# Block-sparse attention with a gated feed-forward: other PSUM slots for the score pass during the value projection, and another place for two loads

**Profile.** The page is one execution under the profiler, slowest core; times in us unless marked ns, Lnnn a source line. Parts: engine busy times, 40 slices in busy tenths (PEclk is TensorE's granted clock), DMA queues, the critical chain, the costliest instruction groups (busy, mean ns, idle before and its releaser), DMA issues.

```text
span 5844.6 us, 57371 instructions; the slowest of 8 cores (5800.5 to 5844.6 us)
## 1 busy us (share of the span) xinstructions
PE 3156.1 (54%) x11513; PEld 1108.2 (19%) x11513; DVE 2488.3 (43%) x5263; ACT 1712.3 (29%) x2627; POOL 286.8 (5%) x301
## 2 busy tenths in 40 slices
PE   1121203333343343776776776776777777678676
PEld 0021101111111111222122122122122122122122
DVE  3431213344434321752652652752652653643553
ACT  2300000000000001354354354354355255245245
POOL 0000010000000000000000000000000000000000
PEclk9965557766676776797787688788788688679688
DMA  2244001111121121111011011010010110100101
GB/s 60 62 78 90 1 6 47 47 40 41 38 51 43 46 49 31 21 24 21 17 28 21 17 28 20 17 28 19 19 28 18 20 28 13 25 19 19 22 19 22
DMA packets 516779, 181.70 MB, mean 31 GB/s; under 512 B 494282, under 2 KB 495474, under 8 KB 516274
## 3 DMA queue, kind: packets, MB, share of 16 engines
q1 hardware_dynamic: 482386, 130.46, 9.8%
q0 software_dynamic: 34080, 47.56, 4.3%
HBM read 142.23 MB, written 39.34 MB: 31 GB/s over the span
## 4 chain that ended last, share of the span: by engine, by line
PE 35%; DVE 21%; DMA 17%; ACT 14%; issue 10%; DVEq 1%; ACTq 1%; POOL 0%; SPq 0%; POOLq 0%
PE pS L847 9%; DVE bm L773 8%; ACT aT L862 7%; PE pA L762 7%; PE pO L815 7%; PE pA L1004 4%; PE pA L516 3%; DMA fW<-wT_r 3%; PE pA L1065 3%; DMA fW<-wT_k 2%; ACT stage L943 2%; DMA nb<-norm_all 2%; DVE fA L501 2%; DMA fW<-wT_v 1%; DVE bis_ge L409 1%
## 5 line engine op out<-in xcount | busy, mean ns | idle before, releaser
L773 DVE TENSOR_REDUCE bm<-pA 128x16 f32<-128x512 f32 x1728 | 1195.4, 692 | 764.8 <-PE pA L762 625.8
L862 ACT ACTIVATE aT<-pS 128x1024 bf16<-128x1024 f32 x1024 | 1049.7, 1025 | 764.7 <-PE pS L847 724.1
L762 PE MATMUL pA<-ktp,qtp 64*128 64x512 bf16 x1728 | 710.5, 422 | 400.0 <-ACT aT L862 115.1
L815 PE MATMUL pO<-aT,vtm 128*65 128x512 bf16 x2048 | 699.5, 427 | 311.6 <-ACT aT L862 310.8
L847 PE MATMUL pS<-rhsc,lhsc 128*128 128x512 bf16 x2048 | 712.4, 436 | 0.1
L516 PE MATMUL pA<-fA,fW 128*128 128x512 bf16 x1536 | 412.0, 420 | 281.3 <-DMA fW<-wT_r 73.6
L417 PE MATMUL pB<-bis_cnt,ones 128*128 128x32 f32 x116 | 35.2, 397 | 683.2 <-DVE bis_cnt L413 683.2
L815 PEld LDWEIGHTS pO<-aT,vtm 128*65 128x65 bf16 x2048 | 233.3, 122 | 647.1 <-issue 499.7
L762 PEld LDWEIGHTS pA<-ktp,qtp 64*128 64x128 bf16 x1728 | 158.8, 95 | 996.7 <-issue 992.0
L773 DVE TENSOR_REDUCE bm<-pO 128x16 f32<-128x512 f32 x320 | 221.3, 692 | 147.0 <-PE pO L762 115.6
L1065 PE MATMUL pA<-xnT,wsl_v 128*128 128x512 bf16 x512 | 177.7, 510 | 180.1 <-DMA out<-stage 131.3
(11 more groups left out here) (150 smaller groups left out, 2549.0 us busy)
## 6 DMA issues: line engine op xcount, KB each, us to landing
xtile<-x SPq DMA_DIRECT2D x64, 512.0 KB
fW<-wT_r SPq DMA_DIRECT2D x64, 256.0 KB
fW<-wT_k SPq DMA_DIRECT2D x64, 256.0 KB
fW<-wT_v SPq DMA_DIRECT2D x64, 256.0 KB
out<-stage SPq DMA_DIRECT2D x32, 512.0 KB
rhsc<-qtp POOLq DMA_DIRECT2D x32, 256.0 KB, 3.5
lhsc<-ktp POOLq DMA_DIRECT2D x32, 256.0 KB, 2.9
bx<-bsm_dram POOLq DMA_DIRECT2D x32, 256.0 KB, 7.5
```

What stands on the lines that cost most here:

```text
L762: e.matmul(pap, qtp[p0:p0 + 64, ts0 + t * 128:ts0 + (t + 1) * 128], ktp[p0:p0 + 64, ts0 + kq * 512:ts0 + (kq + 1) * 512], start=True, stop ...
L773: e.tensor_reduce(bmp[:, kq * 16:(kq + 1) * 16], pap.rearrange("p (k e) -> p k e", e=32), axis=AX.X, op=ALU.max))
L815: e.matmul(pO[0:65, sl * 512:(sl + 1) * 512], vtm[:, (sq * 16 + k) * 130 + hip * 65: (sq * 16 + k) * 130 + hip * 65 + 65], aT[bpar][:, sl ...
L862: e.activation(aT[bpar][:, :], pS[bpar][:, :], AF.Exp, scale=0.125))
```

**Timings so far.**

| what | value |
|---|---|
| time, median of 2 (5849.52 to 5852.84) | 5851.18 us |
| profiled execution: its time | 5846.13 us |
| profiled execution: span of its slowest core | 5844.6 us |
| spans of the eight cores | 5800.5 to 5844.6 us |
| granted TensorE clock, mean of a core | 0.759 to 0.77 of full |
| TensorE busy | 3156.1 us (54%) |
| VectorE busy | 2488.3 us (43%) |
| ScalarE busy | 1712.3 us (29%) |
| VectorE reductions L773 from `pA` | 1728, 692 ns each |
| VectorE reductions L773 from `pO` | 320, 692 ns each |
| one stretch of transposes and units (25.00 us): VectorE busy | 20.32 us |

**Reference program.**

```python
xn = _layernorm(x, axis=-1)
x = x + attn(xn, Wq, bq, Wk, bk, Wv, bv) + ffn(xn, W_r, W_k, W_v, mu_r, mu_k)

# attn, for each of 16 heads (64 channels), in blocks of 32 rows:
low = einsum('bnd,bmd->bnm', Qb.mean(2), Kb.mean(2)) * SCALE      # 64 x 64 block scores
row_max = low.max(-1); norm = low - row_max + 5000 * band
hi_mask = norm >= (1024th largest of norm)                        # blocks computed in full
hi = einsum('bnqd,bnkd->bnqk', Qs, Ks) * SCALE                    # the chosen blocks
max_vals = row maximum of hi over the chosen blocks
hi_out, hi_norm = sums of exp(hi - max_vals) @ Vs, and of the exp
low_attn = exp(low - row_max - 10000 * hi_mask) * BLK             # the other blocks, by their means
den = hi_norm * hi_corr + low_norm * low_corr + 1e-06
out = (hi_out * hi_corr + low_out * low_corr) / den

# ffn: r = sigmoid(xr @ W_r.T); k = relu(xk @ W_k.T)**2; out = r * (k @ W_v.T)
```

**Change tried.** In the value projection's stretches the score units use slots 2 and 3 (`pO`) alone; in the transposes' stretches they rotate over all four as before, in the chunks over slots 0 and 1 as before. And the loads of the slices of `x` and `part_sc` are issued at the start of a head's chunk loop, no longer in `finish`; each of the two buffers keeps its waits.

```diff
-            def emit_phaseA_half(p, hip, sq, u, wide=False):
+            def emit_phaseA_half(p, hip, sq, u, slots=(0, 1)):
...
-                nsl = 4 if wide else 2
-                sl4 = u % nsl
+                sl4 = slots[u % len(slots)]
                 pap = [pA[:, 0:512], pA[:, 512:1024],
                        pO[:, 0:512], pO[:, 512:1024]][sl4]
...
-            def finish(b, par, stg, h, sq, nac_ep):
+            def emit_xf_load(p, hip, sq, par):
+                h = 2 * p + hip
                 r.wait("sync", "sGC", state["ngp_add"][par])
-                nld = r.emit("sync", lambda e, h=h, sq=sq, par=par: e.dma_start(
+                r.emit("sync", lambda e, h=h, sq=sq, par=par: e.dma_start(
                     xtile[par].ap().rearrange("p (i d) -> p i d", i=16),
                     x_in.rearrange("(s i pp) c -> s pp i c", i=16, pp=128)
                     [sq][:, :, h * 64:(h + 1) * 64]))
                 r.wait("sync", "sPE", state["npe_vtr"])
-                nld2 = r.emit("sync", lambda e, h=h, sq=sq, par=par: e.dma_start(
-                    fslice[par].rearrange("p (i d) -> p i d", i=16),
-                    part_sc.rearrange("(s i pp) c -> s pp i c", i=16, pp=128)
-                    [sq][:, :, h * 64:(h + 1) * 64]))
+                state["nld_f"][par] = r.emit(
+                    "sync", lambda e, h=h, sq=sq, par=par: e.dma_start(
+                        fslice[par].rearrange("p (i d) -> p i d", i=16),
+                        part_sc.rearrange("(s i pp) c -> s pp i c", i=16, pp=128)
+                        [sq][:, :, h * 64:(h + 1) * 64]))
+
+            def finish(b, par, stg, h, sq, nac_ep):
                 r.wait("gpsimdc", "sAC", nac_ep)
-                r.wait("gpsimdc", "sSY", nld2)
+                r.wait("gpsimdc", "sSY", state["nld_f"][par])
...
-                def pre_phA():
+                def pre_phA(slots=(0, 1, 2, 3)):
                     for _ in range(2):
                         if upos[0] < 80:
                             emit_phaseA_half(*pre_units[upos[0]][0],
-                                             pre_units[upos[0]][1], wide=True)
+                                             pre_units[upos[0]][1], slots=slots)
                             upos[0] += 1
...
                         vev[n4] = pcons[slot]
-                        pre_phA()
+                        pre_phA(slots=(2, 3))
...
                 for i in range(4):
                     par = i % 2
+                    emit_xf_load(*bhs[i], par)
                     if i < 3:
                         emit_prep(*bhs[i + 1], (i + 1) % 2, state["chunk_pe_end"])
```

More of the change, by code:

```diff
@@ L688, in build_program @@
                      "pcons": [0, 0], "nac_qk": 0, "nsy_part": [0, 0], "ngp_add": [0, 0],
-                     "nst_a2": [0, 0], "pA_free_ac": [0, 0], "pending_w1": None, "npe_vtr": 0}
+                     "nst_a2": [0, 0], "pA_free_ac": [0, 0], "pending_w1": None, "npe_vtr": 0,
+                     "nld_f": [0, 0]}
             def emit_prep_bx(p, hip, sq):
```

**Effect.** The kernel now needs 1.7% less time.

| what | before | after |
|---|---|---|
| time, median (8 and 9 runs) | 5853.46 us | 5757.91 us |
| ratio of after to before | | 0.983, 95% interval 0.9812 to 0.9848 |
| profiled execution: span of its slowest core | 5844.6 us | 5756.4 us |
| granted TensorE clock of that core | 0.76 | 0.762 |
| TensorE busy | 3156.1 us | 3127.6 us |

The kernel is 1.7% faster by the ratio, about 100 us; the two medians are 95.6 us apart and the two profiled spans 88.2 us. VectorE does the same work in the same busy time; TensorE has as many matmuls but 28.5 us less busy time, so some of them ran faster.

What follows compares the result with a forecast made beforehand. TensorE, working in order, was taken to set the pace where the change acts; 48.9 + 28.4 - 5.2 = 72 us of waits removed, about 10 us from the clock, nothing from the loads: 5770 us, range 5738 to 5806 us.

Steps and rivals of the forecast that it cites:

- The waits: Value projection: groups' waits for VectorE (48.9 us) and score matmuls' waits for ScalarE (28.4) go, 5.2 stays; 72 us saved.
- had room in these stretches: Value projection: VectorE has room, with two reductions of 692 ns for each eight matmuls of 1.90 or 3.2 to 3.3 us.
- The clock: Value projection: with shorter gaps some groups may run at the higher clock, 1.90 instead of 3.33 us; about 10 us.
- The loads: Issuing the two loads earlier is worth nothing; the last starts at 5785.5 us, its add at 5836.7 us.
- The feared cost: 32 chunk loops: second head's loads go ahead of the store; 3 us later each means a 24 us loss, about 5875 us.

**Why the prediction was right, and which term was too small.**

The forecast was 5770 us, 81 us less than before; the measured ratio of 0.983 is about 100 us less (95.6 us by the medians). Direction, place and mechanism were right. A group is here the eight matmuls of one step of the value projection, a unit one score matmul of 512 columns; two units follow each group.

**Main cause.** In the value projection the score units now write to the two halves of pO, and no longer to the halves of pA, which ScalarE has yet to read and which the next projection group needs. With this alone and the loads left where they were, the ratio is 0.9832 (0.9797 to 0.9867), as with the whole change. With the units put into pA alone, the opposite, the kernel becomes slower by 1.0% (1.0099, 1.0061 to 1.0137).

**The waits: right.** The prediction took 48.9 us of waits of the projection groups for VectorE and 28.4 us of waits of the units for ScalarE, kept 5.2 us for the first group behind the transposes, and came to 72 us. After the change 5.4 us in 8 waits are left of the first and none of the second: 71.9 us gone on the profiled core, 73.7 us (28.2 + 45.5) by the gaps on the mean of six cores. Nearly all of it reached the end: the two projection stretches became 100.3 us shorter (waits and clock together), the spans of those cores 90.3 us; 5.6 of the 10 us between them arose ahead of the first pair, where no code was changed. It fits that VectorE, which reduces the units' results, had room in these stretches: it was busy for 7.26 of 19.49 us before and for 7.07 of 10.79 us after.

**The clock: right in kind, too small in size.** The term that was too small is the last of the sum, "about 10 us" for groups that run at the higher clock. The groups of eight matmuls became 18.1 us shorter. The pairs of units, for which the sum had no term, became 8.5 us shorter, and that is not all clock: behind the third and the seventh group they ran at the higher clock before and after, and 3.4 us fell away there because the second unit no longer starts late behind a wait (two units took 0.81 us behind a wait and 0.60 us without). So the clock gave between 18.1 and 23.2 us. The sixth group of each pair alone went from 3.43 to 2.08 us, 10.8 us over eight pairs. The granted clock of one second projection rose from 0.76 to 0.87 of full. After the change all but its first group ran at 2.4 GHz. Before it the clock had risen as well, at the end of the first group (granted clock 1.00 from 3688.49 to 3690.00 us), but it fell again: the second group began at 1.2 GHz (0.50 from 3690.67 to 3693.00 us), and the fourth lost the higher clock midway (2.92 us). Of 48 such stretches (eight pairs on six cores), 32 had both units behind the first group at the higher clock and at least half of the next group at the lower one; after the change there was none. What TensorE did before the second group differs: before, 1.20 us of idle time, two units and 1.36 us of idle time; after, no idle time. The gain has a limit: the second group of a pair took 3.56 us before and still 3.50 us after, most likely because the 7.5 us for which the units ahead of it wait for a load (`bx`) stayed; no run took that wait away.

That these gaps, and not the slots themselves, keep the clock down was shown apart. With the old slots and gaps as long as before, but with four unused matmuls in each, the sixth group fell to 1.93 us and the kernel took 0.9965 (0.9949 to 0.9982) of the time before, though it had 256 matmuls more. With the units in pA alone and so one more wait, of 0.78 us, between the two units behind every second group, the fourth and the eighth group rose from 2.18 and 2.35 us to 3.31 and 3.38 us. The Trainium skill, TensorE: Matmul & The Clock Gate, Part 1, says that "the default state is throttled, and activity releases the throttle", and its section "A second HAM failure mode: psum-queue depth-cycling" tells of short idle times between groups of matmuls that make the clock fall back. This case's traces agree with both: unused matmuls in the gaps kept the higher clock, and gaps of 1.2 to 1.4 us on either side of two units left the next group at 3.43 us instead of 2.08 us, with the granted clock falling from 1.00 to 0.50 in the pair told of above.

**The loads: right.** The prediction gave the earlier loads nothing, since the last one already started 51.2 us ahead of its add. Moved alone they give a ratio of 0.9993 (0.9976 to 1.0009), although the last one then starts at 5693.9 us instead of 5785.5. The feared cost, slower chunk loops by the heads' loads running ahead of the store, did not come either: the four loops of the pairs took 2703.8 us before and 2697.5 us with the loads moved alone, on the mean of six cores; with the slots moved alone they took 2707.1 us and with the whole change 2707.3 us. The first group of a pair still waits for the store (131.3 us in 7 before, 130.9 us after).

**What to carry to other kernels.**

When two kinds of work alternate on TensorE, give each its own PSUM buffers for as long as they alternate: here the shared ones made each wait for the other's reader around every second group. Price such a gap at more than its idle time: look at the durations of the matmuls behind it, and where they stand at the lower clock, add what the matmuls behind it would save at the higher one (here about 20 us on top of 72 us of waits). A load that already starts well ahead of its consumer (here 51.2 us) gained nothing by starting earlier. And look for the waits that a change leaves: 62.3 us of waiting for one load, `bx`, stand in the same stretches, and nothing was run to change that.

**What the runs showed of the hardware.**

Unused matmuls can pay for themselves: 256 of them in idle gaps made the kernel faster by 0.35% (ratio 0.9965, 0.9949 to 0.9982), and the groups behind them ran at 2.4 GHz instead of 1.2 GHz (the sixth of a pair 1.93 us instead of 3.43 us). And gaps that are too short to look serious cost the clock: with 1.20 and 1.36 us of idle time around two units the next group of eight took 3.3 us, without them 1.90 us (3.43 and 2.08 us on the mean), although the clock had already risen ahead of the gaps. The fifth group of a pair, behind a stretch of transposes and units (granted clock 0.59 from 3653.80 to 3684.08 us of the kernel before), takes 3.4 to 3.5 us on the mean in all of these kernels, whatever slots the units have; nothing was run to change that.
